# Packing the rows of sixteen experts in full blocks, with masked steps for each (block, expert)

**Profiler page.** The page is one execution under the profiler, slowest core; times in us unless marked ns, Lnnn a source line. Parts: engine busy times, 40 slices in busy tenths (PEclk is TensorE's granted clock), DMA queues, the critical chain, the costliest instruction groups (busy, mean ns, idle before and its releaser), DMA issues.

```text
span 224.9 us, 3939 instructions
## 1 busy us (share of the span) xinstructions
PE 196.4 (87%) x1089; PEld 162.4 (72%) x1089; DVE 144.4 (64%) x378; ACT 90.9 (40%) x240; POOL 132.1 (59%) x142
## 2 busy tenths in 40 slices
PE   1978669599559899999999999999999999995785
PEld 0467547379449797878897888899798798884552
DVE  0399996779995778877774545845455455440575
ACT  0558522352522465755643433334333333329000
POOL 0135439424996844777777777777777777642000
PEclk9999996979979999999999999999999999999589
DMA  6940025786101455676623323222223333102994
GB/s 229 380 160 0 1 96 157 162 181 128 53 0 47 136 177 160 219 234 219 208 84 106 93 93 88 86 93 93 80 90 94 100 82 100 26 2 57 358 351 170
DMA packets 15494, 29.20 MB, mean 130 GB/s; under 512 B 2740, under 2 KB 10041, under 8 KB 15387
## 3 DMA queue, kind: packets, MB, share of 16 engines
q1 hardware_dynamic: 10675, 17.70, 26.2%
q0 software_dynamic: 4512, 10.37, 15.3%
q10 hardware_dynamic: 288, 0.89, 1.0%
HBM read 22.65 MB, written 8.26 MB: 137 GB/s over the span
## 4 chain that ended last, share of the span: by engine, by line
PE 39%; POOL 28%; DVE 12%; issue 9%; DMA 9%; SPq 1%; ACT 1%; POOLq 0%
POOL results L358 13%; POOL xg L352 11%; PE bank L1063 9%; PE bank L1084 7%; PE bank L925 6%; DMA arena<-results 4%; PE bank L954 3%; POOL xn L325 2%; PE bank L1048 2%; PE bank L1073 2%; DMA ca<-const_a 2%; DMA xg<-rows,fetch_i 2%; PE bank L868 2%; DVE arena L596 2%; PE bank L901 2%
## 5 line engine op out<-in xcount | busy, mean ns | idle before, releaser
L358 POOL DMA_INDIRECT results<-result,goal_i x47 | 47.8, 1017 | 22.5 <-issue 12.5
L352 POOL DMA_INDIRECT xg<-rows,fetch_i x47 | 47.3, 1006 | 14.9 <-issue 12.5
L1063 PE MATMUL bank<-split,xg_hi 128*128 x188 | 47.6, 335 | 3.4 <-issue 2.7
L1084 PE MATMUL bank<-arena,e_ht 88*128 x188 | 48.2, 379 | 0.0
L1063 PEld LDWEIGHTS bank<-split,xg_hi 128*128 128x128 f32 x188 | 32.0, 188 | 7.7 <-issue 6.9
L780 DVE TENSOR_TENSOR e_h<-bank,e_silu 128x176 f32<-128x176 f32 x47 | 16.0, 341 | 29.1 <-ACT e_silu L520 28.7
L1084 PEld LDWEIGHTS bank<-arena,e_ht 88*128 88x128 f32 x188 | 31.9, 190 | 2.7 <-issue 0.2
L520 ACT ACTIVATE e_silu<-bank 128x176 f32<-128x176 f32 x47 | 14.9, 317 | 44.1 <-PE bank L1063 44.0
L1063 PE MATMUL bank<-split,xg_lo 128*128 x94 | 30.3, 322 | 0.0
L798 DVE COPY result<-bank 128x256 f32<-128x256 f32 x47 | 19.8, 422 | 13.5 <-PE bank L1084 13.4
L515 ACT CAST xg_hi<-bank 128x256 fp32r<-128x256 f32 x47 | 17.4, 373 | 24.8 <-PE bank L1048 23.9
(11 more groups left out here) (127 smaller groups left out, 293.1 us busy)
## 6 DMA issues: line engine op xcount, KB each, us to landing
e_raw<-w_in SPq DMA_DIRECT2D x16, 352.0 KB, 3.4
arena<-results SPq DMA_DIRECT2D x8, 512.0 KB, 8.1
arena<-w_in SPq DMA_DIRECT2D x1, 2816.0 KB
raw<-wpack SPq DMA_DIRECT2D x3, 385.0 KB, 7.6
x<-xr SPq DMA_DIRECT2D x4, 256.0 KB, 6.5
rows<-xn SPq DMA_DIRECT2D x4, 256.0 KB, 2.3
out_rows<-x SPq DMA_DIRECT2D x8, 128.0 KB, 3.5
xg<-rows,fetch_i POOLq DMA_INDIRECT x47
```

The costliest lines, as they stand in the source:

```text
L352: pool.indirect_dma_start(out=xg[:, slot, :], out_offset=None, in_=rows[:, :], in_offset=bass.IndirectOffsetOnAxis(ap=fetch_i[:, j:j + 1], ...
L358: pool.indirect_dma_start(out=results[:, :], out_offset=bass.IndirectOffsetOnAxis(ap=goal_i[:, j:j + 1], axis=0), in_=result[:, slot, :], ...
L1063: ins = pe.matmul(dst, a[:, par, half, :], split[:, bass.ds(e, 1), w, cols].rearrange("p a n -> p (a n)"), start=False, stop=half == KD - ...
L1084: ins = pe.matmul(dst, e_ht[:, par, half, :], w2[:, bass.ds(e, 1), half, :].rearrange("p a n -> p (a n)"), start=half == 0, stop=half == 1)
```

**Timings so far.**

- time, median of 3 runs: 226.54 us (225.66 to 226.81)
- profiled execution: its time, its span: 226.84 us, 224.9 us
- busy: PE, DVE, POOL, ACT: 196.4, 144.4, 132.1, 90.9 us
- gather `xg<-rows,fetch_i`, x47: 47.3 us busy, 1006 ns each
- copy of a result out of PSUM, x47: 422 ns each
- copy of a one-hot column to `spread`, in the loop: 0.22 us each
- 90 to 100 us: DVE busy, PE busy: 7.90 us, 9.75 us
- 140 to 160 us: DVE, POOL, PE busy: 12.04, 15.43, 19.73 us
- split of shared weights on POOL in the chain at 60.74 us: 3.31 us

**Computes.**

```python
x = x + xattn(layernorm(x), ctx, Wq, bq, Wk, bk)     # x: (4, 256, 256)
# ffn on x2 = layernorm(x).reshape(1024, 256)
scores = softmax(x2 @ gate_w.T)                      # 16 experts
_, indices = top_k(scores, 4)
dense_w = scatter of the 4 scores by indices
for e in range(16):                                  # inner width 176
    h = silu(x2 @ w1[e].T + b1[e]) * (x2 @ w3[e].T + b3[e])
    y += dense_w[:, e, None] * (h @ w2[e].T + b2[e])
z = silu(x2 @ sw1.T + sb1) * (x2 @ sw3.T + sb3) @ sw2.T + sb2   # inner width 352
x = x + (y + z)
```

**Modification.** The 4096 pairs are packed without gaps in 32 blocks of 128 slots. A step is a (block, expert) pair that meet, at most 47: it computes the whole block with that expert, and keeps only the rows of that expert through a mask (`copy_predicated` into `merged`), which is then copied to the block's place in a ring of 20 results. A block is gathered and scattered once, 64 indirect transfers in all in place of 94; gathers run up to 24 blocks ahead into a ring of 20 blocks. Each step's rows come from that ring to `xg` by a DMA of SyncE whose source is addressed by a register. A table of steps (expert, block's place, first and last row) is computed on VectorE and spread over partitions by one matmul. One-hots are made from 16-bit inputs, and both products with them are on VectorE in place of GpSimd and ScalarE. The bias `sb2` goes in by the matmul of `second_bias` in place of eight additions on GpSimd.

```diff
 TH = 2
 HALF = T // TH
 STEPS = SC * TH
-TILES = TOPK * T // P + E - 1
+BLOCKS = TOPK * T // P
+TILES = BLOCKS + E - 1
 JW = TILES + 1
 CH = TT * TOPK
 HCH = CH // 2
 IH = INTER // 2
 RING = 4
+GROUP = 8
+RRING = 20
+GATHERS, SCATTERS = 8, 4
 EW, WRING, LATE = KD * 2 * INTER, 3, 9
 EPS = 1e-5
 GROWS, LO = 128, 32
...
@@ -258,10 +278,27 @@
                                      xn2[:, 2 * b:2 * b + 2, :]).then_inc(rows_out, 16)
                     sp.wait_ge(attn_done, B)
                     sp.dma_start(arena[0:IH, :], w2_in).then_inc(w2_in_s, 16)
-            for e in range(WRING, E):
-                load_expert(e)
+            def load_tile(j, slot):
+                if j < BLOCKS:
+                    sp.wait_ge(gathered[j % GATHERS], 16 * (j // GATHERS + 1))
+                home = sp.value_load(plan[0:1, 1, j:j + 1], min_val=0, max_val=RRING - 1)
+                at_least(sp, t_xt, j - RING + 1)
+                sp.dma_start(xg[:, slot, :], blocks[:, bass.ds(home, 1), :].rearrange("p a d -> p (a d)")).then_inc(fetched[slot], 16)
+            sp.wait_ge(owners_ready, 1)
             for n in range(RING):
-                sp.wait_ge(scattered[n], turn_of(TILES - 1 - (TILES - 1 - n) % RING))
+                load_tile(n, n)
+            def tile(j, slot, par):
+                if j + WRING < E:
+                    load_expert(j + WRING)
+                if j + RING < TILES:
+                    load_tile(j + RING, slot)
+            each_tile(tile)
+            for n in range(SCATTERS):
+                sp.wait_ge(scattered[n], 16 * BLOCKS // SCATTERS)
             sp.wait_ge(t_down, TILES)
             for t in range(TT):
                 sp.dma_start(picked[:, t], results[t * TOPK * P:(t + 1) * TOPK * P, :]
@@ -285,9 +322,12 @@
             for b in range(2):
                 inverse_std(b, mv, veps, rstd, stat_ready, eps_ready, rstd_ready)
+            pool.wait_ge(q_done, TH)
+            pool.wait_ge(k_done, TH)
+            pool.memset(weigh_t, 1.0).then_inc(ones_set, 1)
             pool.wait_ge(cb_in, 16)
             pool.wait_ge(small_hi, 2)
-            pool.tensor_tensor(gate_lo[:], cb[:, GW:SB2].rearrange("p (k e) -> p k e", k=KD), gate_hi[:].bitcast(F32),
+            pool.tensor_tensor(gate_lo[:], cb[:, GW:TAB].rearrange("p (k e) -> p k e", k=KD), gate_hi[:].bitcast(F32),
                                ALU.subtract).then_inc(small_lo, 1)
...
             split_low_up(0, 0)
             split_low_down(0, 0)
             for b in range(B):
                 inverse_std(b, mv2, veps2, rstd2, stat2_ready, eps2_ready, rstd2_ready)
             split_low_up(1, 1)
             split_low_down(1, 1)
...
             low(0, 0)
             low(1, 1)
...
             split_low_up(2, 0)
             low(2, 0)
             split_low_down(2, 0)
+            def gather(t):
+                at_least(pool, gathered[t % GATHERS], 16 * (t // GATHERS))
+                at_least(pool, t_xt, t - RRING + E if t >= RRING else 0)
+                pool.indirect_dma_start(out=blocks[:, t % RRING, :], out_offset=None, in_=rows[:, :],
+                                        in_offset=bass.IndirectOffsetOnAxis(ap=fetch_i[:, t:t + 1], axis=0)
+                                        ).then_inc(gathered[t % GATHERS], 16)
+            def scatter(t):
+                at_least(pool, scattered[t % SCATTERS], 16 * (t // SCATTERS))
+                pool.wait_ge(t_result, min(t + E, TILES))
+                pool.indirect_dma_start(out=results[:, :],
+                                        out_offset=bass.IndirectOffsetOnAxis(ap=goal_i[:, t:t + 1], axis=0),
+                                        in_=result[:, t % RRING, :], in_offset=None).then_inc(scattered[t % SCATTERS], 16)
+            pool.wait_ge(rows_out, 16 * B)
+            pool.wait_ge(fetch_ready, 1)
+            gather(0)
+            gather(1)
             low(3, 1)
...
+            for t in range(2, 5):
+                gather(t)
             low(4, 0)
-            fetch(2, 2)
-            fetch(3, 3)
+            for t in range(5, 8):
+                gather(t)
             low(5, 1)
+            ahead = RRING + 4
+            for t in range(8, ahead):
+                gather(t)
             pool.wait_ge(goal_ready, 1)
...
+            for t in range(BLOCKS):
+                if t + ahead < BLOCKS:
+                    gather(t + ahead)
+                scatter(t)
...
@@ -464,13 +489,6 @@
             copy_logits(3)
             copy_flipped(3)
...
             def gate_step(i, slot, c_slot):
                 act.wait_ge(h1_done, i + 1)
                 act.activation(silu[:, slot, :], bank[:, H1[i], :], ACT.Silu, bias=bias[:, c_slot, 0:1]).then_inc(silu_ready, 1)
...
+            def mark_chosen(b):
+                tiles, shape = slice(2 * b, 2 * b + 2), (P, 2, TOPK, E)
+                link(dve.tensor_tensor(hit[:, tiles], cb[:, COUNT:COUNT + E].unsqueeze(1).unsqueeze(1).broadcast_to(shape),
+                                       top_i[:, tiles, 0:TOPK].unsqueeze(3).broadcast_to(shape), ALU.is_equal))
                 with nc.allow_low_precision(reason="sums of ones, at most one per expert: exact"):
-                    dve.reduce_sum(chosen[:], hit[:].rearrange("p t k e -> p t e k"), AX.X).then_inc(chosen_ready, 1)
+                    dve.reduce_sum(chosen[:, tiles], hit[:, tiles].rearrange("p t k e -> p t e k"),
+                                   AX.X).then_inc(chosen_ready, 1)
+            def running(dst, src):
+                link(dve.tensor_tensor(before, earlier, src.unsqueeze(1).broadcast_to((P, E, E)), ALU.mult))
+                link(dve.reduce_sum(dst, before, AX.X))
             def place():
                 dve.wait_ge(counts_done, 1)
...
+                link(dve.tensor_copy(total[:], bank[:, CNT, P:P + E]))
+                running(start[:], total[:])
+                link(dve.tensor_tensor(slot_of[:], bank[:, CNT, 0:P].rearrange("p (t e) -> p t e", t=TT),
+                                       start[:].unsqueeze(1).broadcast_to((P, TT, E)), ALU.add))
             def locate():
                 dve.wait_ge(rows_out, 16 * B)
                 link(dve.tensor_tensor(slot_hit, hit[:], slot_of[:].unsqueeze(2).broadcast_to((P, TT, TOPK, E)), ALU.mult))
-                with nc.allow_low_precision(reason="whole numbers below 2 ** 13, one of them not zero: exact"):
+                with nc.allow_low_precision(reason="whole numbers below 2 ** 12, one of them not zero: exact"):
                     link(dve.reduce_sum(slot_i[:], slot_hit.rearrange("p t k e -> p (t k) e"), AX.X))
...
+                dve.tensor_scalar(slot_ti[:], slot_i[:], P.bit_length() - 1, None, ALU.arith_shift_right)
+                link(dve.tensor_scalar(slot_ri[:], slot_i[:], P - 1, None, ALU.bitwise_and))
+                dve.tensor_copy(slot_t[:], slot_ti[:])
+                link(dve.tensor_copy(slot_r[:], slot_ri[:]))
+            grid = cb[:, GRID:PAIR].bitcast(BF16).rearrange("p (r c) -> p r c", c=GROUP)
+            pair = cb[:, PAIR:ROW].bitcast(BF16).rearrange("p (g c) -> p g c", c=GROUP)
+            def mark_blocks():
+                shape = (P, CH // GROUP, BLOCKS, GROUP)
+                link(dve.tensor_tensor(in_block, grid[:, 0:BLOCKS].unsqueeze(1).broadcast_to(shape),
+                                       slot_t[:].rearrange("p (g c) -> p g c", c=GROUP).unsqueeze(2).broadcast_to(shape),
+                                       ALU.is_equal))
+                for g in range(CH // GROUP):
+                    dve.tensor_tensor(marks[:, g, 1], in_block[:, g], pair[:, g].unsqueeze(1).broadcast_to((P, BLOCKS, GROUP)),
+                                      ALU.mult)
+                    ins = dve.tensor_scalar(marks[:, g, 0], in_block[:, g], cb[:, ROW:ROW + 1], None, ALU.mult)
+                ins.then_inc(marked, 1)
+            def mark_rows(g):
+                shape = (P, P, GROUP)
+                dve.tensor_tensor(in_row[:, g], grid, slot_r[:, g * GROUP:(g + 1) * GROUP].unsqueeze(1).broadcast_to(shape),
                                   ALU.is_equal).then_inc(in_row_ready, 1)
+            def fetch_table():
+                dve.wait_ge(found_done, 1)
+                row, pair_of = (bank[:, CNT, INV].rearrange("p (a j) -> p a j", a=2)[:, a] for a in range(2))
+                link(dve.tensor_copy(pair_i[:], pair_of))
+                link(dve.tensor_scalar(tile_i[:], pair_i[:], TOPK.bit_length() - 1, P.bit_length() - 1,
+                                       ALU.arith_shift_right, ALU.logical_shift_left))
+                dve.tensor_tensor(fetch_i[:], row, tile_i[:], ALU.add).then_inc(fetch_ready, 1)
+                dve.scalar_tensor_tensor(goal_i[:], pair_i[:], float(P), row, ALU.mult, ALU.add).then_inc(goal_ready, 1)
+            def steps():
+                dve.tensor_copy(edge[:, 0, :], start[:])
+                dve.tensor_tensor(edge[:, 1, :], start[:], total[:], ALU.add)
+                link(dve.memset(shared[:], 0.0))
```

(163 more changed lines are left out.)

146 lines of the change are left out of this document (30 added, 116 removed).

**Forecast.** TensorE was taken to set the pace in the expert loop, with GpSimd just as full before the change. Terms -1 + 4.5 - 4 - 1.3 = -1.8 us gave 224.8 us, range 218.5 to 231.5 us.

**Outcome.** The kernel now needs 3.9% more time.

| | before | after |
|---|---|---|
| time, median of 4 runs | 226.16 us (225.66 to 226.81) | 236.09 us (233.99 to 237.81) |
| ratio | | 1.0389, 95% interval 1.0331 to 1.0447: slower |
| profiled execution: time, span | 226.84 us, 224.9 us | 233.99 us, 232.2 us |
| busy: PE, DVE, POOL | 196.4, 144.4, 132.1 us | 201.4, 152.5, 89.2 us |

A forecast was written before the change was run, and what follows sets the result against it.

The forecast's parts named there:

- the price of the load: Expert loop, VectorE: predicated copy (0.42 us), register load and SBUF copy (0.22 us) together add 0.7 us a step.
- the stage ahead of the loop: Ahead of the loop: GpSimd products go and one-hots shrink, against small VectorE operations for the table; gain of 1 us.
- strongest way to a slower kernel: Load and waits make 1 us a step, VectorE sets 3.3 us in first 13 steps; 231 us, no chance of its own.
- The first 13 steps: Expert loop, where VectorE also splits weights: steps become 2.8 to 3.0 us, costing about 4.5 us.
- The other 34 steps: Rest of the expert loop: with GpSimd no longer setting the pace, each wins 0.12 us, 4 us in all.
- One scatter of 1.3 us: Behind the loop: one of two scatters falls away, saving 1.3 us.

**Why the prediction was wrong.**

The prediction was 224.8 us (218.5 to 231.5) and rather a gain; the kernel took 236.09 us against 226.16 us, a ratio of 1.0389.

**The main cause is a register load on VectorE that stands behind a wait for VectorE's own predicated copy, in each of the 47 steps.** VectorE is idle for 0.78 us between the two copies of a step. With the load left out and everything else of the change kept, the kernel took 227.18 us, ratio 0.9991 to the kernel before. With the load kept but moved ahead of the waits it took 227.57 us. With a second load in the same place it took 258.63 us. So it is the place and not the load. The same load added to the kernel before, behind its wait for TensorE, changed nothing (ratio 0.9972): in the first 13 steps it ran while VectorE still worked on a 0.89 us split, and in the later ones it fell into time in which VectorE was idle anyway.

**The step that failed is the price of the load: it was put at less than half a microsecond (0.7 us for what is added to a step, less the second copy), and charged in the first 13 steps only.** In the traces it cost about 4.9 us in those 13 steps, 3.2 us in the steps behind them and 2.0 us behind the loop, where the sum had nothing for it. A second term had the wrong sign: the stage ahead of the loop. Step by step:

- *Predicated copy, register load and second copy add 0.7 us to a step.* They added 1.1 us. The predicated copy took 0.445 us against 0.422 for the copy it replaces, the second copy 0.31 us where 0.22 was assumed, and the gap between them was 0.78 us. The prediction did name a dearer load (1 us a step) as its strongest way to a slower kernel, but took it for the less likely one and ended it at 231 us.
- *The first 13 steps lose 4.5 us, at 2.8 to 3.0 us each.* In the trace they lost 3.7 us, at 2.88 us each, but that the number is near is luck. The 0.7 us was 0.4 too small, and the 0.33 us of idle time taken from before was too small as well: where nothing held them up, VectorE's five instructions of such a step followed each other in 1.85 us, so 0.57 us of the 2.42 was free, and 1.85 and 1.1 us make the 2.95 us of the trace. With the load left out these 13 tiles took 32.52 us, less than the 33.69 us of before: there the two copies fit into the step (2.51 us, VectorE idle for 0.2 us of it), and all of the loss was the gap.
- *The other 34 steps win 0.12 us each, 4 us.* Right about what GpSimd was holding back, wrong that it would be seen. Tiles 13 to 43 took 80.84 us before and 79.09 us after, a gain of 1.75 us; with the load left out, 75.85 us, a gain of 5.0 us, at 2.45 us a tile. So the load took 3.2 us in steps in which VectorE seemed to have room. Of these, 1.1 us fell on the first two, and 0.7 us on the one right behind a reduction of 1.06 us on VectorE (3.57 us against 2.87).
- *One scatter of 1.3 us falls away behind the loop.* It did not: in both kernels the last three scatters wait for the last three results that VectorE copies, and they start 1.3 us apart before and 1.8 us apart after. The last three results came at 1.63 and 1.82 us from one predicated copy to the next, and from the start of tile 44 to the end the kernel takes 2.25 us more. With the load left out the scatters start 1.3 us apart again.
- *Ahead of the loop 1 us is gained.* The loop starts 3.07 us later, and 4.05 us later counted from VectorE's instruction that writes the slots (31.85 against 27.80 us), which before and after both have. The two GpSimd products did leave the chain, GpSimd's split behind them fell from 3.31 to 1.28 us, and four 16-bit one-hots took 2.49 us together, better than the halving of 6.47 us (3.57 and 2.90) that was assumed. Against that TensorE waited 4.05 us for a table of steps that keeps VectorE from 64.11 to 71.7 us, and the six matmuls behind the wait then took 2.93 us at a granted clock of 0.50 (1.2 GHz). With TensorE's matmul for the table moved to a later place the wait fell to 0.36 us and these six took 1.65 us, but the kernel took 235.27 us, no shown difference: GpSimd had three gathers (two before) ahead of its last split of shared weights, and the loop waited for that. How much each of table, wait and gathers holds was not tried alone.

Without the load the time is near that of before because gain and loss cancel: in the trace of that kernel 6.2 us are won in tiles 0 to 43, and 4.2 us are given back in front of the loop and 2.9 us from tile 44 on.

The Trainium skill fits the cause: its page "Advanced Engine Details and Errata", section "Sequencer and Instruction Queues", says that engine instructions are pushed into a queue, in which they wait for their semaphores, while a control instruction is executed by the sequencer itself. The traces agree: moved ahead of the waits, the load is hidden behind the queued 0.88 us split in the first 13 steps, and the gap is 0.15 us and not 0.78.

**What to carry to other kernels.**

In these kernels a register load cost its engine nothing while that engine still had queued work, and its full length when it stood behind a wait for the engine's own last instruction (0.78 us of idle time in each step). So load the register at the head of the sequence, before such waits, and look in the timeline for an idle time whose releaser is the engine itself. Charge such a load in every stage, behind the loop too. And where one engine is relieved, write down which engine receives the work in each stage: here GpSimd lost 43 us of busy time, and the stage ahead of the loop still became 4 us longer, behind VectorE's table, TensorE's wait for it and one more gather ahead of GpSimd's last split. Two executions are compared from an instruction that both have ahead of the edit, not from the start of the span: here that point moved by up to 1.7 us.

**What the runs showed that was not expected.**

A further register load costs 0.62 us of VectorE where it is exposed (the gap of 0.78 us became 1.40 us with a second one), of which the sequencer's records for one load show 0.30 and 0.19 us. That is twice the 0.31 us copy of 128x256 whose place it gives.

Small VectorE operations between SBUF tensors took longer where GpSimd ran an elementwise operation beside them. In the table of steps one comparison of 16 columns took 1.87 us where its neighbours took 0.22 us, and it ended with GpSimd's subtraction; VectorE and then GpSimd in the timeline of the changed kernel:

```profile
66.88 0.22 DVE L766 SCALAR_TENSOR_TENSOR by_step<-step_n,cb,shared 128x16 f32<-128x16 f32 x1
67.03 1.87 DVE L767 TENSOR_SCALAR by_step<-step_n,cb 128x16 f32<-128x16 f32 x1
```

```profile
67.58 1.27 POOL L358 TENSOR_TENSOR split<-spare,split 128x512 fp32r<-128x512 f32 x1
```

The first ends at 68.90 us and GpSimd's at 68.85 us. In the kernel with the table's matmul moved later, GpSimd's operation fell on another small one, which took 0.26 us in the changed kernel:

```profile
68.00 1.83 DVE L764 SCALAR_TENSOR_TENSOR by_step<-step_n,cb,total 128x16 f32<-128x16 f32 x1
```

```profile
68.49 1.29 POOL L358 TENSOR_TENSOR split<-spare,split 128x512 fp32r<-128x512 f32 x1
```

The Trainium skill's page "SBUF — State Buffer", section "Who interferes with whom", describes a port pair that VectorE and GpSimd share, which one of them holds for a whole instruction while the other is blocked. The ends of these rows agree with it (68.90 and 68.85 us, 69.83 and 69.78 us); that VectorE's rows start about half a microsecond ahead of GpSimd's is left open by them, and no run here took GpSimd's operation away.
